# Halo projections of two pairs joined into one set of products

**Profiler page.** The page is one execution under the profiler, slowest core; times in us unless marked ns, Lnnn a source line. Parts: engine busy times, 40 slices in busy tenths (PEclk is TensorE's granted clock), DMA queues, the critical chain, the costliest instruction groups (busy, mean ns, idle before and its releaser), DMA issues.

```text
span 270.3 us, 6157 instructions; the slowest of 8 cores (267.0 to 270.3 us)
## 1 busy us (share of the span) xinstructions
PE 259.9 (96%) x2104; PEld 234.5 (87%) x2104; DVE 202.3 (75%) x427; ACT 151.3 (56%) x328; POOL 174.2 (64%) x159
## 2 busy tenths in 40 slices
PE   6999999999999999999999999999999989999990
PEld 6787999899899899999989989989974979898880
DVE  5862378699599789969967889899876656775733
ACT  4444573847637655854934764655481566765620
POOL 7064496987985995896695598599555075354230
PEclk9998999999999999999999999999997999999998
DMA  6998559448448727508907624924410219655002
GB/s 154 247 343 287 135 158 209 169 152 164 155 153 227 244 78 236 196 19 225 344 39 206 187 78 144 203 87 122 139 52 3 76 28 307 184 189 152 2 4 84
DMA packets 15252, 41.75 MB, mean 154 GB/s; under 512 B 1840, under 2 KB 6128, under 8 KB 12912
## 3 DMA queue, kind: packets, MB, share of 16 engines
q1 hardware_dynamic: 15216, 41.30, 52.5%
HBM read 40.74 MB, written 0.56 MB: 153 GB/s over the span
## 4 chain that ended last, share of the span: by engine, by line
PE 88%; DVE 6%; issue 2%; ACT 2%; DMA 1%; DVEq 0%; ACTq 0%
PE bank L1355 17%; PE bank L1356 16%; PE bank L1357 16%; PE bank L1570 3%; PE bank L1821 3%; PE bank L1823 3%; PE bank L1826 3%; PE bank L1592 3%; PE bank L1644 3%; PE bank L1637 2%; PE bank L1638 2%; PE bank L1603 2%; PE bank L1582 2%; PE bank L1362 2%; DVE cc L995 1%
## 5 line engine op out<-in xcount | busy, mean ns | idle before, releaser
L543 POOL TENSOR_TENSOR w_lo<-w_raw,w_hi 128x512 fp32r<-128x512 f32 x84 | 120.7, 1452 | 46.6 <-ACT w_hi L638 36.1
L1355 PE MATMUL bank<-hT_hi,w_hi 128*128 128x256 f32 x308 | 89.6, 291 | 0.1
L1356 PE MATMUL bank<-hT_lo,w_hi 128*128 128x256 f32 x308 | 87.1, 283 | 0.0
L1357 PE MATMUL bank<-hT_hi,w_lo 128*128 128x256 f32 x308 | 87.0, 283 | 0.0
L1355 PEld LDWEIGHTS bank<-hT_hi,w_hi 128*128 128x128 f32 x308 | 58.9, 191 | 3.4 <-issue 1.4
L638 ACT CAST w_hi<-w_raw 128x512 fp32r<-128x512 f32 x96 | 58.6, 620 | 2.1 <-PE bank L1826 1.3
L1356 PEld LDWEIGHTS bank<-hT_lo,w_hi 128*128 128x128 f32 x308 | 58.9, 191 | 0.6
L1357 PEld LDWEIGHTS bank<-hT_hi,w_lo 128*128 128x128 f32 x308 | 58.8, 191 | 0.0
L1089 DVE SCALAR_TENSOR_TENSOR wb_sum<-o_raw,col,wb_sum 128x512 f32<-128x512 f32 x16 | 26.4, 1649 | 0.0
L569 POOL TENSOR_TENSOR yy_sum<-yy_sum,y_sq 128x256 f32<-128x256 f32 x15 | 15.0, 1001 | 10.3 <-ACT y_sq L749 10.3
L959 DVE TENSOR_TENSOR w_lo<-w_raw,w_hi 128x512 fp32r<-128x512 f32 x12 | 14.5, 1205 | 8.1 <-ACT w_hi L638 8.1
(11 more groups left out here) (219 smaller groups left out, 547.2 us busy)
## 6 DMA issues: line engine op xcount, KB each, us to landing
w_raw<-w_blocks_dram SPq DMA_DIRECT2D x14, 1024.0 KB, 7.1
w_raw<-w_blocks_dram SPq DMA_DIRECT2D x16, 512.0 KB, 4.8
o_raw<-w_out_dram SPq DMA_DIRECT2D x16, 256.0 KB, 7.4
w_mod_sb<-w_mod_dram SPq DMA_DIRECT2D x4, 1024.0 KB, 11.2
w_mod_sb<-w_mod_first_dram SPq DMA_DIRECT2D x8, 256.0 KB, 7.3
w_raw<-w_blocks_dram SPq DMA_DIRECT2D x8, 256.0 KB, 9.4
e_hT<-cum_rows_scratch SPq DMA_DIRECT2D x16, 128.0 KB, 7.0
cum_b<-cum_rows_scratch SPq DMA_DIRECT2D x14, 128.0 KB, 7.6
```

What stands on the lines that cost most here:

```text
L543: nc.gpsimd.tensor_tensor(w_lo[m % 2][:, part], w_raw[m % 2][:, part], w_hi[m % 2][:, part].bitcast(F32), ALU.subtract).then_inc(wlo_pool, 1)
L1355: nc.tensor.matmul(bank, lhsT=hi_l, rhs=hi_r, start=start, stop=False)
L1356: nc.tensor.matmul(bank, lhsT=hi_l, rhs=lo_r, start=False, stop=False)
L1357: return nc.tensor.matmul(bank, lhsT=lo_l, rhs=hi_r, start=False, stop=stop)
```

**Timings so far.**

| what | value |
|---|---|
| median of 3 runs | 272.31 us |
| profiled execution | 272.04 us, span 270.3 us |
| spans of the 8 cores | 267.0 to 270.3 us |
| TensorE products busy | 259.9 us (96%) |
| VectorE busy | 202.3 us (75%) |
| ScalarE busy | 151.3 us (56%) |
| GpSimd busy | 174.2 us (64%) |
| chain that ended last | TensorE 88%, VectorE 6% |
| granted TensorE clock, core 0 | 0.984 |

**Task.**

```python
h = _layernorm(x) * (1 + ca) + sa
zxbca = h @ W_in.T                       # 512 -> 4 * 2048 + 32
x_t, z_t, b_t, c_t, a_log = split(zxbca)
decay = exp(-exp(a_log))
def step(states, inp):                   # one token after the other
    states = states * dec[:, :, None, None] + xt[..., None] * bt[:, :, None, :]
    yt = einsum('bhpn,bhn->bhp', states, ct) + xt * D
y = scan(step) * silu(z_t)
```

**Change tried.** In the six steps s = 1 to 6, which are followed by two pairs, the halos of both coming pairs are projected where that of the first was, by twelve products with 512 moving columns in place of two sets of twelve with 256. For one access pattern over both, the split weights of both buffers lie in one tensor, and VectorE copies both X halos in one instruction. Pairs 0, 1, 2 and 15 keep a set of their own. In core:

```diff
-        w_hi = [sb(f"w_hi{i}", [P, WB], F32R) for i in range(2)]
-        w_lo = [sb(f"w_lo{i}", [P, WB], F32R) for i in range(2)]
+        w_hi_both, w_lo_both = sb("w_hi", [P, 2, WB], F32R), sb("w_lo", [P, 2, WB], F32R)
+        w_hi, w_lo = ([both[:, i] for i in range(2)] for both in (w_hi_both, w_lo_both))
...
+        def halo_at(n):
+            return 2 * P * (n % 2)
+        def halos_joined(s):
+            return 0 < s < STEPS - 2
...
+            def both_halos_by_token(n):
+                dve.wait_ge(halo_psum, n + 2)
+                dve.wait_ge(dstate_psum, STEP_OF[n])
+                nc.vector.tensor_copy(x_halo_both[:], ps[2][:].rearrange("p (i m n) -> p i m n", i=2, m=2)[:, :, 1])\
+                    .then_inc(xhalo_ready, 2)
+                scaled_halo(n)
+                scaled_halo(n + 1)
...
-                halo_by_token(nxt[0])
+                if halos_joined(s):
+                    both_halos_by_token(nxt[0])
+                else:
+                    halo_by_token(nxt[0])
...
-                halo_by_token(nxt[1])
+                if not halos_joined(s):
+                    halo_by_token(nxt[1])
...
+            def project_both_halos(n):
+                pe.wait_ge(xtok_ready, STEP_OF[n])
+                pe.wait_ge(xhalo_ready, n)
+                pe.wait_ge(bhalo_ready, n)
+                for mat in (B_, X_):
+                    high_made(pe, n + 1, mat)
+                    low_made(pe, n + 1, mat)
+                hi, lo = (w[:].rearrange("p i (m k n) -> p i m k n", m=4, k=KT)[:, :, 0:2] for w in (w_hi_both, w_lo_both))
+                for k in range(KT):
+                    ins = three(ps[2][:].rearrange("p (i m n) -> p i m n", i=2, m=2), hT_hi[:, k, 0:HALO],
+                                hT_lo[:, k, 0:HALO], hi[:, :, :, k, :], lo[:, :, :, k, :], k == 0, k == KT - 1)
+                ins.then_inc(halo_psum, 2)
...
-                project_halo_of(n)
+                if halos_joined(s):
+                    project_both_halos(n)
+                else:
+                    project_halo_of(n)
...
-                    for project_one in (project_b, project_x, project_c, project_halo_of, project_z):
+                    for project_one in (project_b, project_x, project_c):
                         project_one(nxt[1])
+                    if not halos_joined(s):
+                        project_halo_of(nxt[1])
+                    project_z(nxt[1])
```

More of the change, by code:

```diff
@@ L110, in adaln_block @@
         gate = [sb(f"gate{i}", [P, OWN]) for i in range(2)]
-        x_halo = [sb(f"x_halo{i}", [P, P]) for i in range(2)]
+        x_halo_both = sb("x_halo", [P, 2, P])
+        x_halo = [x_halo_both[:, 1 - i] for i in range(2)]
         b_halo = [sb(f"b_halo{i}", [P, P]) for i in range(2)]
@@ L1071, in out_low, with scaled_halo @@
                                                ALU.subtract).then_inc(olo_ready, 1)
+            def scaled_halo(n):
+                first = halo_at(n)
+                nc.vector.tensor_tensor(halves(b_halo[side(n)][:]), halves(ps[2][:, first:first + P]),
+                                        by_head(w_end[:, 0, 2 * n:2 * n + 2]), ALU.mult).then_inc(bhalo_ready, 1)
             def halo_by_token(n):
-                i = side(n)
+                first = halo_at(n) + P
                 dve.wait_ge(halo_psum, n + 1)
                 since(dve, dstate_psum, STEP_OF[n])
-                nc.vector.tensor_copy(x_halo[i][:], ps[2][:, P:2 * P]).then_inc(xhalo_ready, 1)
-                nc.vector.tensor_tensor(halves(b_halo[i][:]), halves(ps[2][:, 0:P]),
-                                        by_head(w_end[:, 0, 2 * n:2 * n + 2]), ALU.mult).then_inc(bhalo_ready, 1)
+                nc.vector.tensor_copy(x_halo[side(n)], ps[2][:, first:first + P]).then_inc(xhalo_ready, 1)
+                scaled_halo(n)
[4 more added lines that the diff above has]
+                    .then_inc(xhalo_ready, 2)
+                scaled_halo(n)
+                scaled_halo(n + 1)
             def gamma_sum(n):
@@ L1474, in project_halo @@
             def project_halo(n):
-                both = [w[n % 2][:].rearrange("p (m k n) -> p m k n", m=4, k=KT)[:, 0:2] for w in (w_hi, w_lo)]
+                both = [w[n % 2].rearrange("p (m k n) -> p m k n", m=4, k=KT)[:, 0:2] for w in (w_hi, w_lo)]
+                at = halo_at(n)
                 for k in range(KT):
-                    ins = three(ps[2][:, 0:2 * P].rearrange("p (m n) -> p m n", m=2), hT_hi[:, k, 0:HALO],
+                    ins = three(ps[2][:, at:at + 2 * P].rearrange("p (m n) -> p m n", m=2), hT_hi[:, k, 0:HALO],
                                 hT_lo[:, k, 0:HALO], both[0][:, :, k, :], both[1][:, :, k, :], k == 0, k == KT - 1)
                 ins.then_inc(halo_psum, 1)
+            def project_both_halos(n):
[10 more added lines that the diff above has]
+                ins.then_inc(halo_psum, 2)
             def rate_rows():
@@ L1578, in state_parts @@
                     i = side(u)
-                    for c, (b, x_by) in enumerate(((b_halo[i][:], x_halo[i][:]), (b_tok[:, i], x_tok[:, i, 0, :]))):
+                    for c, (b, x_by) in enumerate(((b_halo[i][:], x_halo[i]), (b_tok[:, i], x_tok[:, i, 0, :]))):
                         for a, head in enumerate(head_of_pair):
```

**Forecast.** The prediction took TensorE to set the pace in the mixer's steps: six joined sets save 0.6 to 1.0 us, and waits of 0 to 0.2 us a step eat part or all. It forecast 272.0 us, range 271.0 to 273.7 us.

**After the run.** Change in run time: +0.99%.

| | before | after |
|---|---|---|
| median | 272.28 us (272.18 to 272.75, 4 runs) | 274.67 us (273.87 to 276.92, 4 runs) |
| ratio | | 1.0099, 95% interval 1.0066 to 1.0131 |
| profiled execution | 272.04 us, span 270.3 us | 273.87 us, span 272.0 us |
| spans of the 8 cores | 267.0 to 270.3 us | 269.8 to 272.0 us |
| VectorE busy | 202.3 us (75%) | 213.4 us (78%) |

A forecast was written before the change was run, and what follows sets the result against it.

The forecast's parts named there:

- The saving: TensorE, halo products of six joined steps: one wide set saves 0.10 to 0.16 us, 0.6 to 1.0 us in all.
- GpSimd's lateness: GpSimd's X low parts, needed at the first halo: ready near 123.4 us, just in time, waits 0 to 0.2 us a step.
- the 1.5 us of slack: Step shown, before the change: GpSimd's fourth split (X) ends about 122.04 us, the halo starts at 123.50 us.
- the longer set: Twelve wide halo products push the Z projection, states and second pair's B and X back by 1.34 to 1.44 us.
- VectorE's part: VectorE's saved copy was said to lie off TensorE's path; no size was given.
- The strongest way to the other side: GpSimd's chain ends 0.4 us late in six steps: 2.4 us outweigh 0.8 us saved, 273.9 us; slower had chance 0.30.

**Why the prediction was wrong.**

The main cause of the measured outcome: the joined set (one set of twelve products for the halos of both coming pairs) needs the second pair's X weights earlier and pushes the first pair's Z projection and the states later by 1.3 us, and by up to 2.0 us where the set itself had to wait. GpSimd, which makes the low part of these weights (the X split), could not follow the first: TensorE waited 1.5 us ahead of the set over four of the six steps, and those steps lost 1.8 us by it. VectorE could not absorb the second ahead of step 7, the last step of two pairs, which grew by 1.13 us. Against that stand 0.8 us of saving, which gives the 2.08 us that steps 1 to 7 lost; the kernel went from 272.28 to 274.67 us. With joining kept to the first five steps and GpSimd's sums moved behind the X split, seven steps took 144.68 us, against 147.46 us as changed and 145.38 us before.

- **The saving was right.** I forecast 0.10 to 0.16 us for each joined set. It is 0.14 us wherever nothing waits: 21.53 us for 21.68 us in step 1. Two sets of 256 columns at the same place took 0.12 to 0.15 us more in steps 1, 2, 5 and 6 (0.02 to 0.03 us in steps 3 and 4, where the wait ahead of them was 0.1 us shorter). The Trainium skill, page "TensorE: Matmul & The Clock Gate", section "Back-to-back issue gap", gives a fixed part of 2.5 ns on top of the columns for an isolated product. The rows here, a stream of products with a weight load each, do not agree: starts are 0.120 us apart for 256 columns and 0.230 us for 512, so the fixed part by these rows is about 10 ns (2 times 0.120 less 0.230), and the rows decide.

- **GpSimd's lateness was the right mechanism with too small a size.** I said that nearly all of the 1.5 us of slack would be spent and expected waits of 0 to 0.2 us in a step. The waits were 0.22, 0.31, 0.32 and 0.63 us in steps 2, 3, 4 and 6, and none in steps 1 and 5. In step 4, which I had read, the slack was 1.8 us (the halo 7.93 us into the step, X there at 6.17 us; I had put X at a mean split's length and so 0.3 us too late). I had moved GpSimd's chain by the longer set alone, 1.34 to 1.44 us, and that term was right: the splits started 1.44 us later in the step. But X moved by 1.9 us, to 8.06 us, as the four splits up to it took 5.90 us in place of 5.45 us: two of them took 1.75 and 1.72 us beside VectorE's sums over 512 columns, where before one took 1.6 us (undisturbed it is 1.29 us). The set starts 0.18 us after X is there, which makes the wait of 0.32 us. And the slack was not the same in every step: in step 6 it was 0.95 us, X moved by 1.4 us, and there the wait was longest. A wait did not make the next one longer by much: with VectorE's halo copies moved behind the y products, the waits were 0.22 us in each of steps 2, 3 and 4, though nothing had waited ahead of step 2. With GpSimd's two sums moved behind the X split the waits were gone in all four steps.

- **The step that failed: VectorE's part was called off the path.** I counted on its side a saved copy and nothing else. Its busy share over the whole page (75%) hides the stretch that mattered. From the gate product of step 6 to its first result that TensorE needs in step 7 (`b_tok`), VectorE works for 13.6 us almost without a gap, before the change and after it (13.5 us). The gate product cannot start ahead of the Z projection, which the change pushed back. The kernel before had 0.4 us to spare at the end of that run (VectorE had step 7's decayed scores ready 4.99 us into the step, TensorE wanted them at 5.40 us), and on one core it had nothing to spare: step 7 took 15.29 us there for 14.47 us on the other seven. After, the run began 2.1 us later in step 6, which is itself 0.6 us longer, so it ended 1.45 us later in step 7; `b_tok` and the scores held TensorE, and the step grew by 1.13 us. With the last two sums of that run left out, step 7 took 14.47 us again and nothing else changed.

- **The strongest way to the other side had the right sign, and its time was 273.9 us.** It took GpSimd's lateness for 2.4 us in all, where it cost 1.8 us, and knew nothing of step 7; the measured time is 0.8 us above it. So its nearness is in part luck. The forecast of 272.0 us and the range to 273.7 us rested on one chain where there were two.

- **VectorE's operations became longer, and I had not looked for it.** Four decay arguments of 128x128 took 3.6 to 3.7 us in place of 1.14 us where GpSimd's late splits ran beside them. The Trainium skill, page "SBUF — State Buffer", section "Who interferes with whom", says that a VectorE instruction with two inputs in SBUF contends with a GpSimd instruction that reads SBUF, and that this contention is an exclusive lock. The traces agree: the four arguments, with both tensor inputs in SBUF, took between 0.34 and 1.38 us each, 1.29 us being the length of an undisturbed split; the state updates beside other splits, with one input in PSUM, stayed at 0.29 us. This was a follower of the lateness: with the sums moved the arguments of these four steps were back at 1.14 us. It brought little of step 7's loss: ScalarE's part of the gate, which stands behind the Z projection, ended at 174.49 us and the gate product began at 174.63 us, so the long arguments held it for at most 0.14 us of the 2.1 us.

**What to carry to other kernels.**

Joining two sets of work keeps the busier engine shorter by what the issue costs, here 0.14 us of 2.88, and moves everything between them by a whole set. Read the slack of every engine that feeds the earlier needs and of every engine that drains what is pushed back, each in its own stretch and in every step of the series, and take the last step by itself: its tail has no next step to hide in. Where the shift is near the slack, ask what the shifted work will now run beside: here that made four splits 0.45 us longer.

**What the runs showed of the hardware.**

Beside a running GpSimd tensor operation, a VectorE operation with two SBUF inputs is often held for up to the length of that operation, whatever its own width. Two sums over 128x1 took 1.06 and 1.32 us next to GpSimd's splits (0.52 us for the first on six cores of another run), where the same two over 128x512 took 1.06 and 1.78 us in the changed kernel. Narrowing such an operation saves less than its width says; leaving it out, or placing it where GpSimd is idle, saves more: 128x128 operations took 0.34 us alone and up to 1.38 us beside a split. It goes both ways: splits of 1.29 us took 1.72 to 1.78 us beside VectorE's sums over 512 columns.
